# Row work of a four-layer graph network hung on later tiles, and a root taken out of its turn

**Profiler page.** One profiled execution on the slowest core, in us unless ns is written; L12 is line 12 of the kernel. 1 busy time (PEld: TensorE's weight loads), 2 busy tenths in 40 slices (PEclk: granted clock), 3 DMA queues, 4 the chain that ended last, 5 costly groups with the idle time before them and its releaser, 6 DMA issues.

```text
span 1482.5 us, 22886 instructions
## 1 busy us (share of the span) xinstructions
PE 1305.4 (88%) x8326; PEld 1106.2 (75%) x8326; DVE 1173.0 (79%) x1993; ACT 1062.3 (72%) x1916; POOL 387.8 (26%) x887
## 2 busy tenths in 40 slices
PE   5377998999948998899899899999999999999991
PEld 3266776888837988898888888777778777778881
DVE  3879996688779999999999477777777776777772
ACT  3457777676758998999898566767666667777762
POOL 0001002000000101101110103655555543565445
PEclk9678998999978999999999999999999999999996
DMA  9999975888844444444444547464755556657530
GB/s 328 401 368 364 345 279 202 312 324 320 335 185 171 171 171 171 157 170 158 149 165 171 227 171 283 154 249 166 279 204 200 206 197 250 250 234 281 217 113 14
DMA packets 80144, 337.66 MB, mean 228 GB/s; under 512 B 3616, under 2 KB 12960, under 8 KB 73376
## 3 DMA queue, kind: packets, MB, share of 16 engines
q1 hardware_dynamic: 68752, 315.11, 56.4%
q10 hardware_dynamic: 11280, 21.11, 3.8%
HBM read 313.13 MB, written 23.07 MB: 227 GB/s over the span
## 4 chain that ended last, share of the span: by engine, by line
PE 39%; DVE 33%; POOL 13%; DMA 5%; ACT 4%; issue 4%; SPq 3%; POOLq 0%; ACTq 0%
PE TP L554 6%; PE TP L642 6%; POOL ps L1409 6%; DVE ring L1296 5%; DVE ring L1286 5%; PE OT L576 4%; DVE R L1292 4%; PE OT L578 4%; DMA ring<-in_adj_dram 4%; PE OT L577 4%; PE OT L665 3%; PE OT L666 3%; PE OT L667 3%; DVE e_beside L1296 3%; DVE e_beside L1286 2%
## 5 line engine op out<-in xcount | busy, mean ns | idle before, releaser
L1134 DVE TENSOR_TENSOR lo<-TP,hi 128x512 fp32r<-128x512 f32 x352 | 240.1, 688 | 104.1 <-ACT hi L851 102.8
L703 PE MATMUL OT<-H,ET 128*128 128x128 f32 x2048 | 286.6, 284 | 39.0 <-ACT ET L962 37.7
L703 PEld LDWEIGHTS OT<-H,ET 128*128 128x128 f32 x2048 | 253.1, 195 | 62.9 <-ACT ET L962 59.0
L851 ACT ACTIVATE hi<-TP 128x512 fp32r<-128x512 f32 x352 | 207.6, 594 | 124.7 <-PE TP L554 123.0
L1087 DVE TENSOR_TENSOR lo<-TP,hi 128x512 fp32r<-128x512 f32 x256 | 172.8, 687 | 68.1 <-ACT hi L781 65.5
L781 ACT ACTIVATE hi<-TP 128x512 fp32r<-128x512 f32 x256 | 151.9, 597 | 104.1 <-PE TP L642 94.6
L554 PE MATMUL TP<-idf,ring 128*128 128x128 f32 x1408 | 210.9, 272 | 0.0
L554 PEld LDWEIGHTS TP<-idf,ring 128*128 128x128 f32 x1408 | 175.3, 140 | 46.3 <-issue 0.2
L642 PE MATMUL TP<-idf,ring 128*128 128x128 f32 x1024 | 160.8, 282 | 21.7 <-DMA ring<-in_adj_dram 21.7
L642 PEld LDWEIGHTS TP<-idf,ring 128*128 128x128 f32 x1024 | 133.7, 146 | 60.6 <-DMA ring<-in_adj_dram 17.3
L962 ACT ACTIVATE ET<-TP 128x512 f32<-128x512 f32 x256 | 144.0, 633 | 12.7 <-PE TP L688 12.5
(11 more groups left out here) (181 smaller groups left out, 2703.1 us busy)
## 6 DMA issues: line engine op xcount, KB each, us to landing
ring<-in_adj_dram SPq DMA_DIRECT2D x124, 2048.0 KB, 8.7
ring<-at_scratch SPq DMA_DIRECT2D x20, 2048.0 KB, 8.1
at_scratch<-ring ACTq DMA_DIRECT2D x20, 1024.0 KB, 7.6
ring<-in_adj_dram SPq DMA_DIRECT2D x4, 1024.0 KB, 8.5
H<-in_L_gnn_inlayer_dram SPq DMA_DIRECT2D x2, 1024.0 KB, 7.9
e_beside<-in_L_gnn_inlayer_dram SPq DMA_DIRECT2D x2, 1024.0 KB, 12.8
out_dram<-X SPq DMA_DIRECT2D x8, 256.0 KB, 7.2
W<-in_L_gnn_W_dram ACTq DMA_DIRECT2D x1, 128.0 KB, 4.1
```

The costliest lines, as they stand in the source:

```text
L703: mm = pe.matmul(OT[i // R4][:, r * P:(r + 1) * P], ET[:, g % BUFS, k, :], H[:, g * R4 + k, :], start=(g == 0 and k == 0), stop=(g == GROU ...
L851: act.activation(hi[:, n % BUFS, :].rearrange("p (r m) -> p r m", r=R4), src, ACT.Copy)\
L1134: dve.tensor_tensor(lo[:, n % BUFS, :].rearrange("p (r m) -> p r m", r=R4), src, hi[:, n % BUFS, :].bitcast(F32).rearrange("p (r m) -> p r ...
```

**Timings so far.**

- three runs, median (lowest, highest): 1485.85 us (1483.5, 1486.87)
- the profiled execution, its span: 1484.3 us, 1482.5 us
- mean granted clock of TensorE: 0.954
- TensorE matmul busy: 1305.4 us (88%)
- DVE busy: 1173.0 us (79%)
- ACT busy: 1062.3 us (72%)
- POOL busy: 387.8 us (26%)

**Reference program.**

```python
# layer 2
h = relu(layernorm(x)); A = adj + I; d = (rowsum(A) + 1e-8) ** -0.5
x = x + relu(((d * A * d.T) @ h) @ weight)
# layer 3
h = relu(layernorm(x))
log0(y) = arctanh(clip(|y|)) * y / |y|;  exp0(v) = tanh(|v|) * v / |v|   # per row
def h_mul(x, W): return exp0(log0(x) @ W)
def h_add(x, y):                               # x2, y2: squared norms, xy: dot product
    return ((1 + 2*xy + y2) * x + (1 - x2) * y) / (1 + 2*xy + x2*y2)
e = h_add(h_mul(h, embed), embed_bias)
neigh = exp0(adj @ log0(e))
x = x + h_add(h_mul(concat(h, neigh), layer), layer_bias)
```

**Change tried.** The steps are now written as numbers and all but a few are larger; the formulas are gone. With the formulas worked out:

| step | before | after | | step | before | after |
|---|---|---|---|---|---|---|
| TURN_H | 18 | 20 | | LATE2 | 45 | 53 |
| EMBED_H | 20 | 23 | | TAKE_PQ3 | 6 | 9 |
| LOGS2 | 21 | 24 | | TANH3 | 11 | 14 |
| TAKE_PQ2 | 22 | 26 | | LOGS3 | 15 | 18 |
| DOT2 | 24 | 28 | | W3 | 21 | 23 |
| TANH2 | 28 | 33 | | TANH3B | 29 | 33 |
| MOBIUS2 | 33 | 38 | | MOBIUS3 | 34 | 38 |
| LOGS2B | 40 | 49 | | | | |

ACT's squares move by one step (of hw) or three (of hv) more than the constant they hang on. On POOL, the root for the norm of block s + 1 goes ahead of the last log map of block s. The last quarters of blocks 0 and 1 of layer 3 are now worked in turn, tile by tile; by the rule of `BASE` (at least 28 steps between blocks) this moves the base of layer 3's blocks by +7 steps (blocks 0 to 6) and +3 (block 7).

```diff
-TURNS += grouped(2, of_blocks(2, range(2), range(QUARTERS - 1))) + grouped(2, of_blocks(2, range(2), [QUARTERS - 1]))
+TURNS += grouped(2, of_blocks(2, range(2), range(QUARTERS - 1))) + [of_blocks(2, range(2), [QUARTERS - 1])]
...
-TURN_H, EMBED_H, TAKE_PQ2, DOT2 = 18, 20, 22, 24
...
+TURN_H, EMBED_H, LOGS2, TAKE_PQ2, DOT2, TANH2, MOBIUS2, LOGS2B, LATE2 = 20, 23, 24, 26, 28, 33, 38, 49, 53
+TAKE_PQ3, TANH3, LOGS3, W3, TANH3B, MOBIUS3 = 9, 14, 18, 23, 33, 38
...
             def post2(s, j):
-                if j == TURN_H - 1:
+                if j == TURN_H:
                     act.wait_ge(hw_ready, s + 1)
                     squares(hw, sq1, sq1_ready, 0)
-                if j == TURN_H:
+                if j == TURN_H + 1:
                     squares(hw, sq1, sq1_ready, 1)
-                if j == TURN_H + 1:
+                if j == TURN_H + 2:
                     take_hT(s)
...
-                if j == MOBIUS2 + 3:
+                if j == MOBIUS2 + 6:
                     act.wait_ge(mixed, s + 1)
                     squares(hv, sq3, sq3_ready, 0)
-                if j == MOBIUS2 + 4:
+                if j == MOBIUS2 + 7:
                     squares(hv, sq3, sq3_ready, 1)
...
-                if j == W3 + 3:
+                if j == W3 + 6:
                     act.wait_ge(w_ready, s + 1)
                     squares(hv, sq2, sq2_ready, 0)
-                if j == W3 + 4:
+                if j == W3 + 7:
                     squares(hv, sq2, sq2_ready, 1)
...
             def post2(s):
-                root(3, s)
                 pool.wait_ge(sq1_ready, s + 1)
                 ch = Chain(s * PER2)
                 log_map(ch, sc0[:, :], sq1[:, :], s * 2 + 1)
                 mix(ch, sq2[:, :], y2[:, 0:1], sc0[:, :], s + 1, s + 1, s + 1)
+                if s < BLOCKS - 1:
+                    root(3, s + 1)
                 pool.wait_ge(sq3_ready, s + 1)
                 log_map(ch, sc1[:, :], sq3[:, :], s * 2 + 2, s_ready, s + 1)
...
             pool.wait_ge(y2_done, 2)
+            root(3, 0)
             for s in range(0, BLOCKS):
                 post2(s)
```

More of the change, by code:

```diff
@@ L12 @@
 import itertools
-import math
 from contextlib import ExitStack
```

**Outcome.** New time over old: 0.9973, so close to no change.

| | before | after |
|---|---|---|
| median of 9 runs (lowest, highest), us | 1485.19 (1482.49, 1487.21) | 1481.14 (1478.81, 1482.70) |
| the profiled execution, its span, us | 1484.3, 1482.5 | 1482.7, 1480.9 |
| layer 2: first turn to the copy of block 7's sums, us | 307.95 | 300.83 |
| layer 3: from there to the end of the last product, us | 287.33 | 286.55 |
| tail: from there to the end of the span, us | 32.81 | 37.90 |

The ratio is 0.9973, with a 95% interval of 0.9964 to 0.9983: faster by 0.27%. The three stretches are cut at points that the timelines of both kernels show: TensorE's first turn (854.41 and 855.62 us), ACT's copy of the last sums of layer 2 (1162.36 and 1156.45 us) and the last product's end (1449.69 and 1443.00 us). Layer 2 gave 7.1 us, layer 3 0.8 us, the tail took 5.1 us back.

The account below looks back on a forecast made before the run. The prediction took TensorE to have the most work, held up by a closed chain of waits over ACT, POOL and DVE in layer 2. Its sum was 1485.9 - 26 + 2 = 1462 us, range 1449 to 1475.

Parts of the forecast that it names:

- TensorE is the engine with the most work, held up through the others: Layers 2 and 3: TensorE has most work, in layer 2 busy 36.38 and 37.89 us of 40, but other engines delay it.
- The chain closes on itself through POOL's root, and opening it frees layer 2: Layer 2: waits run from hv to hv in 39.87 us; taking the root ahead of the last log map opens the loop.
- 26 us come back, about 20 in layer 2 and 6 in layer 3: Layers 2 and 3: shorter waits return 26 us, about 20 in layer 2, where the loop opens, and 6 in layer 3.
- The tail may lose 2 us: Tail: layer 3's blocks start 3 to 7 steps later, block 6's mix falls further into the last block's chain; 2 us lost.
- The prediction's own way to slower: Loop waits slack, covered by TensorE's buffers; last two blocks' chains collide on POOL, tail some 5 us longer: about 1490 us; 0.05.

**Why the prediction was right in its direction and wrong in its size.**

**The main cause.** TensorE's largest wait, that of its weight loads for DVE's `lo` (the second part of each split tile), did not fall: 14.6 us in layer 2 before the change, 15.3 after. The change lengthened most distances and took away the waits they had caused, but it kept the mixing of layer 2 five steps behind the tanh that it needs and moved it onto the steps where the next block's first pieces lie. So DVE went on waiting for POOL and fell behind, TensorE got only 8 us back over both layers, and the tail took 5 of them. Moving the mixing (with the squares that hang on it) two steps further brought the time from 1481.14 to 1474.52 us (ratio to the kernel before 0.9931, 0.9916 to 0.9945). That is 6.6 of the 19 us by which the time missed the forecast of 1462; the tail took 3 more than forecast. What the rest comes from is read from traces: in layer 2 mostly DVE working two blocks' pieces at once, and no run took that away with a gain in time.

**"TensorE is the engine with the most work, held up through the others": right.** Layer 2's length, less what TensorE's weight loads wait for DVE and ACT in it, is 283 to 286 us in the kernel before, in the one after and in five variants, while the length itself runs from 296.3 to 308.0 us. (With the root put back, at a lower clock, it is 297 us.) The waits of the weight loads were the right account; the matmuls' own waits (9.5 us in layer 2 after the change, where the loads wait 15.8) show less. The Trainium skill's "Perfetto Trace Analysis", section "Identifying the Most-Contended Engine", says that matmul busy time is a poor measure of how near TensorE is to its limit, and that the kernel's rate of matmul work and the busy share of the weight loads are to be used. On the first the traces agree: for the same matmuls of layer 2 they show 294.8 us of busy time before the change and 291.3 after, so part of it is waiting. The second no run here tests.

**"The chain closes on itself through POOL's root, and opening it frees layer 2": half right.** The root had to move: with the new steps and the root in its old place DVE waited some 7 us for it in each of six blocks, and the time was 1535.2 us. But this loop was not what kept TensorE waiting afterwards. With POOL's log maps of layer 2 shortened by some 7 us per block in all, layer 2 got 1.7 us shorter and the time stayed (1479.9 us). Reading the chain of waits as the limit was the mistake. Whether the root alone, moved with the old steps, would have gained anything was not run.

**"26 us come back, about 20 in layer 2 and 6 in layer 3": the mis-sized term.** Layer 2 gave 7.1 us, layer 3 0.8 us. The 20 us had been read from TensorE's idle time in two stretches of 40 us, 2.1 and 3.6 us each; over the whole of layer 2 its matmuls were idle 13.1 us. By the waits of the weight loads, 24.9 us, the forecast needed four fifths of them to vanish. What it took for removed was partly replaced:
- In layer 2 the waits of TensorE's weight loads went from 24.9 to 15.8 us. Those for `hw` (the features of layer 3) and for its turned copy, 10.3 us, fell to 0.5, but those for `lo` grew from 14.6 to 15.3 us.
- Behind `lo` stood DVE's wait at the mixing, 1.5 us in some blocks and 3.1 to 3.5 in others. From the tanh to the mixing's coefficients POOL took 5.8 us in a block where it had waited for the tanh (1000.36 to 1006.20 us), and five steps were as little as 4.6 us where turned and stored tiles alternate (1.84 us a pair). Two more steps cut these waits of DVE from 12.5 to 0.7 us (890 to 1165 us), but the waits of the weight loads in layer 2 only from 15.8 to 12.7: most of DVE's waiting had cost TensorE nothing.
- With the mixing two steps later and POOL's log maps shortened, DVE waited for POOL nowhere in layer 2, and TensorE still lost 9.9 us to `lo`: in each of five blocks its three waits fell where DVE worked two blocks' pieces without a gap, 12.3 us in the one looked at. With the mixing six steps later than in the changed kernel, and the logarithms later too, 7.1 us of these waits were left, but ACT's pieces then met in the same way: TensorE waited 9.0 us for one copy and the time was 1480.8 us. Whether some placement avoids both was not tried.
- In layer 3 DVE's waits at the last mixing (four of 3.1 us) are gone, but those where the two halves are combined (`W3`) rose from 2.4 to 8.8 us. `W3` moved by two steps, the logarithm ahead of it by three. This is read from the two traces; no run isolates it, nor the new order of the tiles in the last quarters of layer 3's first two blocks.

**"The tail may lose 2 us": right in its cause, too small.** It lost 5.1 us: 1.2 because ACT copied the last sums behind block 6's squares, 2.7 because POOL was still in block 6's mix, and about 1 because POOL's next instructions ran slower (1.54 and 1.44 instead of 1.04 us each). With the blocks of layer 3 27 steps apart instead of 28, the tail got 2.9 us back, and layer 3 gave 1.3 of it away. The prediction's own way to slower was that the waits in the loop are slack which TensorE's buffers cover and that the tail grows by some 5 us. Its second half came true. Its first held in part: the waits on `hw` had cost TensorE 9.8 us in layer 2, those of DVE at the mixing little.

**What to carry to other kernels.**

When small work is hung on the steps of a main loop, lay the pieces of neighbouring blocks on one axis, modulo the block's length, for each engine: a distance that is long enough for one chain may put two blocks' pieces on the same steps, and moving them on may only move the bunch to the next engine. Give each hop the time that it takes in the part of the loop that runs fastest; one hop left two steps too short cost 6.6 us in the median here (4.5 us in the two layers of the traces), more than the 4 us that the whole change brought. Size a gain by what the bounding engine itself waits, and look at what else would hold it an instant later before all of that is counted.

**What was not expected of the hardware.**

POOL's power instruction on 128 x 4 numbers took 1.04 us in the tail with DVE idle, and 1.54 us when it started beside DVE's mixing (its next small instruction 0.44 instead of 0.23 us). The Trainium skill's "SBUF — State Buffer", section "SBUF: two separate sides", describes a pair of ports that DVE, with two inputs from SBUF, and GpSimd can only hold in turn. The trace agrees so far that POOL's instruction took half a microsecond longer. It differs in that DVE was not held up: its three pieces started 0.61 and 0.72 us apart, and 0.61 and 0.71 us where POOL was idle (from 1464.35 us).

With the root put back behind the last log map, TensorE's weight loads waited 5.5 to 7.1 us at one place in each of six blocks, and its granted clock in the stretches of layer 2 behind 930 us averaged 0.91 to 0.93 instead of 1.00. In a stretch of 40 us, a mean of 0.91 is, as an estimate, some 7 us at the lower of its two levels (1.2 GHz in place of 2.4); they lie at and behind the wait (0.59 from 985 to 990 us, where the matmuls stood still until 989.5, and 0.73 from 990 to 995). Layer 2 grew by 47.1 us, the waits of the weight loads by 35.4 (15.8 to 51.2 us). The lower clock is a likely cause of the rest; no run isolates it.
